# The value product of a channel mix: from native fp32 to three fp32r products of halves

## The chip, the cores and the metric

The kernel runs on one core of a Trainium2 chip. A core has five engines with instruction queues of their own: TensorE (PE in the profile, with its weight loads as PEld), VectorE (DVE), ScalarE (ACT), GpSimd (POOL) and SyncE (SP, which here only starts DMAs). Each runs its queue strictly in the order in which the program wrote it, and they meet through semaphores. The metric is the device time of one execution in microseconds.

## The reference

An input `x` of 4096 tokens by 256 is normalised, and two branches of it are added to `x`. One is an RWKV layer (time mix, then channel mix), the other a mixture of eight experts of which each token takes two. The change touches the channel mix alone:

```
h  = layer_norm(x1); hh = time_shift(h)
kk = (h*cm_mk + hh*(1-cm_mk)) @ Wkey.T      # 256 -> 1024
kv = silu(kk) @ Wval.T                      # 1024 -> 256, the "value product" of this document
sr = sigmoid((h*cm_mr + hh*(1-cm_mr)) @ Wcr.T)
x1 = x1 + sr * kv
```

## The kernel before, in words

The tokens are worked off in NB = 8 blocks of BT = 512. Features lie on the 128 partitions and tokens along the free dimension, so most operands are 128x512 or 128x1024 (two chunks of 256 features). The whole is a software pipeline written out by hand: after a prologue, a loop over p (called a pass here) holds for each engine the list of what it does, and in pass p four blocks are under way: n = p+1 (time mix products), a = p (output product and second norm), c = p-1 (channel mix: gate, keys, values), f = p-2 (finish), and e = p-1, the expert whose weights are being split. Nothing but these lists and the semaphores sets the order. Pass 1 is written out in the prologue; passes 2 to 8 are the loop; then follows the expert stage with 71 tiles, each of one "up" and one "down" product, with a scatter-add of its result to memory by POOL.

What the change and the prediction speak of:

- **Products of halves** (`product`, line 1462). The input is split into a high part of type fp32r, which ACT writes by a Copy (`high`), and a low part, which DVE writes as the difference (`low`, line 1092). The weights lie as `whi` and `wlo`. Each product is then three matmuls: high by high, high weights by low, low weights by high.
- **The key side.** `keys(c, q)` for q = 0..7 makes 128 of the 1024 keys in one of two PSUM banks (6 and 7, in turn); `key(c, q)` on ACT applies Silu to it into `sk` (line 716).
- **The value product** `values(c, q)` (line 1551): two matmuls, 128x128 weights by `sk`, in native fp32, summed over q in PSUM banks 0 and 1. `sk` is a ring of eight buffers.
- `gates(c)` on ACT makes tanh of the gate product into `tc` (line 707). `gated(f)` on DVE (line 1189) multiplies it with the value sum into `uu`. `gated_turn(f)` on PE (line 1530) transposes `uu`, and `finished(f)` on DVE (line 1195) adds it.
- `out_product(a)` (line 1510) needs `received(n)` of the pass before (line 1150), and `residual(a)` on DVE (line 1164) needs `out_product(a)`. `second_spread(a)` comes next, then POOL's `mix_root`, ACT's `second_norm` and PE's `second_turn`.
- The routing of the experts is small DVE work (`route_pick`, `route_gain`, `route_bases`, `route_slots`, `route_experts`, `route_rows`, `early_scales`), spread over the passes; POOL scatters 64 columns of slots in passes 4 to 6, and `table_in` on ACT reads them back.
- `expert_squares(e)`, `expert_sums(e)`, `expert_top`, `expert_scale`, `expert_high` and `expert_low` (lines 724, 1561, 1201, 738, 1222) scale and split an expert's weights.

The head of a pass on PE before: `out_product(a)`, `gate_product(c)`, `gated_turn(f)`, `first_turn(n)`, then the keys. On DVE: `gated(f)`, `residual(a)`, `second_spread(a)`, `finished(f)`.

Of the kernel before, what the change touches and what calls it, by code (L numbers as in the profile page):

```python
# [15 lines left out]
P = 128  # L16
# [41 lines left out]
def build(nc, x, vecs, gate, wmix, wexp, out):  # L58
    ctx = ExitStack()
    with ctx:  # L60
# [98 lines left out]
        uu = tensor("uu", [P, HC, BT], F32)  # L159
        SK = 8  # L160
        sk = [tensor(f"sk{u}", [P, BT], F32) for u in range(SK)]
# [28 lines left out]
        wval = tensor("wval", [P, KQ * H], F32)  # L190
# [84 lines left out]
        m_kk, m_sk, m_val = Signal("m_kk"), Signal("m_sk"), Signal("m_val")  # L275
        wv_ld = D("wv_ld")
# [53 lines left out]
        def _(sp):  # L330
# [30 lines left out]
            sp.dma_start(out[T:T + P, :], av[:, 0, 0:H]).then_inc(*o_zero.one)  # L361
            norm_io(2)
# [211 lines left out]
        def _(act):  # L574
# [128 lines left out]
            def gates(b):  # L703

                act.wait_ge(*m_cr.at(b + 1))
                need(act, m_u, b)
# [10 lines left out]

            def expert_squares(e):
# [3 lines left out]
                if e == 0:  # L722
                    act.wait_ge(*wst_lo.at(2))
# [3 lines left out]
            def x_act(i):  # L727
# [4 lines left out]
                act.activation(xs[i % XR][:, 0:H], xg[i % GR][:], ACT.Copy, scale=XS).then_inc(*e_xhi.one)  # L732

# [9 lines left out]
            norm_turned(0)  # L743
            gate_out(0)
            high_k(0)
# [3 lines left out]
            norm_turned(1)  # L749
            high_r(0)  # L750
            weightings(0)
            gate_out(1)
            first_norm(1)
            norm_turned(2)
            logits(0)
            receptance(0)
            norm_turned(3)
            logits(1)
            gate_out(2)
# [5 lines left out]
            logits(3)  # L765
            norm_turned(5)
            high_k(1)
            turned(1, h2t, 0, LG2, LB2)
            gate_out(4)
            norm_turned(6)  # L770
            high_v(1)
            high_r(1)
            deltas(1)
            gate_out(5)
            weightings(1)
            logits(4)
            norm_turned(7)
            gate_out(6)
            logits(5)
            receptance(1)  # L780
            high_cr(0)
            logits(6)
            gate_out(7)
            expert_squares(0)
            logits(7)
            first_norm(2)
            high_ck(0)
            gates(0)
            key(0, 0)
            turned(0, ht, 2, LG1, LB1)  # L790
            key(0, 1)
            second_norm(1)
            high_k(2)
            key(0, 2)
            high_v(2)
            expert_high(0, 0)
            high_r(2)
            key(0, 3)
            turned(1, h2t, 1, LG2, LB2)
            deltas(2)  # L800
            key(0, 4)
            expert_high(0, 1)
            zero_slots()
            key(0, 5)
            key(0, 6)
            high_cr(1)
            weightings(2)
# [4 lines left out]
            key(0, 7)  # L812

            for p in range(2, NB + 2):
                n, a, c, e = p + 1, p, p - 1, p - 1
                if there(n):
                    first_norm(n)
                if there(c):
                    gates(c)
                    key(c, 0)  # L820
                if there(n):
                    turned(0, ht, n, LG1, LB1)
                if there(c):
                    key(c, 1)
                if there(e):
                    expert_squares(e)
                if there(c):
                    key(c, 2)
                if there(n):
                    high_v(n)  # L830
                    high_k(n)
                if p == 3:
                    counts_out()
                if p in (1, 2):
                    route_exp(p - 1)
                if there(c):
                    key(c, 3)
                if there(a):
                    second_norm(a)
                if there(c):  # L840
                    key(c, 4)
# [915 lines left out]
```

## Time and profile before

| what | value |
|---|---|
| median of three runs | 710.09 us (709.11 to 712.04) |
| the profiled execution | 711.2 us |
| its span, first to last instruction | 709.4 us |
| mean granted TensorE clock | 0.989 |
| busy: PE, DVE, ACT, POOL | 665.9, 432.6, 391.5, 308.8 us |

The profiled execution is 1.8 us longer than its span, and 1.1 us over the median. The start lasts until about 73 us, passes 1 to 8 until about 405 us, and the expert stage until the end.

### The profile page before, as it was taken

The page shows a single profiled execution, that of the slowest core. Times are in us where ns is not written, and L with a number is a line of the kernel's source. Part 1 is how long each engine was busy: PE and PEld are TensorE (multiplying, and loading weights), DVE is VectorE, ACT ScalarE, POOL GpSimd, SP SyncE. Part 2 cuts the span into 40 slices and gives each one's busy share as a digit, 9 for nine tenths or more (in the row PEclk, how much of TensorE's full clock was granted, in tenths as well). Part 3 has the DMA queues.
Part 4 walks back from the last instruction along what each step waited for, and adds up shares of the span by engine and source line. Part 5 has one row for each costly group of instructions (what it writes and reads, how often), then busy time and mean ns, then how long its engine had stood idle before and what let it go on. Part 6 is the DMA issues. An engine that isn't in the chain of part 4 may idle for free.

```text
span 709.4 us, 11553 instructions
## 1 busy us (share of the span) xinstructions
PE 665.9 (94%) x3274; PEld 422.7 (60%) x3275; DVE 432.6 (61%) x763; ACT 391.5 (55%) x617; POOL 308.8 (44%) x293
## 2 busy tenths in 40 slices
PE   2899999999999999999999999899999999999992
PEld 1455676667767676676666545455556565555562
DVE  6899698786878858857485354344444444444530
ACT  3556865875748757386453244445545454554541
POOL 6442000000006877673321016556666667666643
PEclk9999999999999999999999999999999999999996
DMA  9633104215051250524249998999999999999974
GB/s 317 239 120 110 70 32 158 82 49 219 2 207 60 81 189 2 207 61 182 56 93 336 419 224 143 141 159 168 159 162 169 156 166 167 161 168 146 187 118 59
DMA packets 155866, 105.36 MB, mean 149 GB/s; under 512 B 119504, under 2 KB 148432, under 8 KB 154544
## 3 DMA queue, kind: packets, MB, share of 16 engines
q1 hardware_dynamic: 139856, 86.03, 45.4%
q0 software_dynamic: 15680, 18.69, 18.4%
q8 instruction: 19, 0.31, 0.2%
q14 instruction: 23, 0.19, 0.1%
q10 hardware_dynamic: 288, 0.15, 0.1%
HBM read 47.93 MB, written 28.97 MB: 108 GB/s over the span
## 4 chain that ended last, share of the span: by engine, by line
PE 77%; DVE 7%; DMA 6%; ACT 5%; issue 3%; POOL 1%; POOLq 0%; ACTq 0%; DVEq 0%
PE ps L1689 22%; PE ps L1462 21%; PE ps L1551 12%; PE ps L1700 11%; DMA out<-yb,slot_to 5%; PE ps L1510 4%; PE ps L1424 2%; PE ps L1440 2%; PE ps L1561 1%; PE ps L1530 1%; DVE flo L1092 1%; POOL out L552 1%; DVE ew L1222 1%; ACT ht L648 1%; ACT squares L724 1%
## 5 line engine op out<-in xcount | busy, mean ns | idle before, releaser
L1689 PE MATMUL ps<-ew,xt 128*128 x852 | 195.1, 379 | 0.0
L552 POOL DMA_INDIRECT out<-yb,slot_to x71 | 112.7, 1587 | 135.4 <-DMA out<-yb,slot_to 78.0
L1689 PEld LDWEIGHTS ps<-ew,xt 128*128 128x128 f16 x852 | 83.3, 98 | 86.4 <-issue 0.8
L1399 DVE SCALAR_TENSOR_TENSOR hh<-ps,gsc,sa 128x512 f32<-128x512 f32 x71 | 53.3, 750 | 130.0 <-ACT sa L875 126.2
L1551 PE MATMUL ps<-sk,wval 128*128 128x512 f32 x256 | 114.9, 592 | 0.0
L1700 PE MATMUL ps<-ew,htr 128*128 x852 | 106.0, 274 | 9.2 <-issue 6.2
L875 ACT ACTIVATE sa<-ps,unx 128x512 f32<-128x512 f32 x71 | 48.8, 687 | 115.9 <-PE ps L1689 115.8
L1700 PEld LDWEIGHTS ps<-ew,htr 128*128 128x128 f16 x852 | 79.9, 98 | 43.0 <-issue 27.9
L507 POOL DMA_INDIRECT slot_scratch<-pay,slot x64 | 78.5, 1227 | 23.7 <-issue 19.5
L537 POOL DMA_INDIRECT xg<-xn_scratch,slot_from x71 | 73.6, 1037 | 34.0 <-DVE xs L1254 22.6
L1551 PEld LDWEIGHTS ps<-sk,wval 128*128 128x128 f32 x256 | 47.7, 190 | 49.1 <-issue 46.0
L491 POOL TENSOR_SCALAR rstd<-mv 128x4 f32<-128x4 f32 x8 | 2.0, 252 | 168.4 <-DVE mv L1175 168.4
L1462 PE MATMUL ps<-chi,whi 128*128 128x512 f32 x160 | 69.8, 436 | 0.8 <-ACT tc L707 0.7
L1405 DVE TENSOR_TENSOR hs<-hh,hs 128x512 f16<-128x512 f32 x71 | 49.5, 697 | 27.6 <-ACT hs L882 27.0
L882 ACT ACTIVATE hs<-hh 128x512 f16<-128x512 f32 x71 | 44.7, 629 | 38.6 <-DVE hh L1399 37.1
L1462 PE MATMUL ps<-chi,wlo 128*128 128x512 f32 x160 | 63.2, 395 | 0.0
L1462 PE MATMUL ps<-clo,whi 128*128 128x512 f32 x160 | 63.1, 394 | 0.0
L716 ACT ACTIVATE sk<-ps 128x512 f32<-128x512 f32 x64 | 37.4, 600 | 30.0 <-PE ps L1462 30.0
L1462 PE MATMUL ps<-fhi,whi 128*128 128x512 f32 x96 | 40.7, 424 | 4.0 <-DVE flo L1092 3.9
L1462 PE MATMUL ps<-fhi,wlo 128*128 128x512 f32 x96 | 38.0, 396 | 0.0
L1462 PE MATMUL ps<-flo,whi 128*128 128x512 f32 x96 | 38.0, 396 | 0.0
L1462 PEld LDWEIGHTS ps<-chi,whi 128*128 128x128 f32 x160 | 30.1, 188 | 10.9 <-issue 2.8
(186 smaller groups left out, 961.7 us busy)
## 6 DMA issues: line engine op xcount, KB each, us to landing
stage<-wexp_in SPq DMA_DIRECT2D x8, 1536.0 KB, 9.8
ew_scratch<-ew SPq DMA_DIRECT2D x14, 768.0 KB, 6.1
ew<-ew_scratch SPq DMA_DIRECT2D x14, 768.0 KB, 13.2
x<-x_in SPq DMA_DIRECT2D x8, 512.0 KB, 6.5
xx<-x_in SPq DMA_DIRECT2D x8, 512.0 KB, 4.4
out<-xx SPq DMA_DIRECT2D x8, 512.0 KB, 3.0
xn_scratch<-xq SPq DMA_DIRECT2D x6, 512.0 KB, 3.1
xn<-xn_scratch SPq DMA_DIRECT2D x6, 512.0 KB, 4.3
```

Source lines behind the costliest of these rows:

```text
L507: pool.indirect_dma_start(out=slot_d, out_offset=rows_of(slot, i), in_=pay[:, 2 * i:2 * i + 2], in_offset=None).then_inc(*r_sc.one)
L537: pool.indirect_dma_start(out=xg[i % GR][:], out_offset=None, in_=xn_d, in_offset=rows_of(slot_from, i)).then_inc(*e_g[i % GR].one)
L552: pool.indirect_dma_start(out=out, out_offset=rows_of(slot_to, i), in_=yb[i % YR][:], in_offset=None, compute_op=ALU.add).then_inc(*e_add[ ...
L716: act.activation(sk[n % SK][:], ps[:, 6 + q % 2, :], ACT.Silu).then_inc(*m_sk.one)
L875: act.activation(sa[i % 2][:], ps[:, UP[i % 2][0], :], ACT.Silu, scale=unx[:, i:i + 1]).then_inc(*e_sa.one)
L882: act.activation(hs[i % 2][:, 0:F], hh[i % 2][:], ACT.Copy).then_inc(*e_hhi.one)
L1399: dve.scalar_tensor_tensor(hh[i % 2][:], ps[:, UP[i % 2][1], :], gsc[:, i:i + 1], sa[i % 2][:], ALU.mult, ALU.mult).then_inc(*e_h.one)
L1405: dve.tensor_tensor(hs[i % 2][:, F:2 * F], hh[i % 2][:], hs[i % 2][:, 0:F], ALU.subtract).then_inc(*e_hlo.one)
L1462: last = pe.matmul(ps[:, bank, :], ww[:, a:a + P], t[:, c, :], start=(c == 0 and i == 0), stop=(c == HC - 1 and i == 2))
L1551: last = pe.matmul(ps[:, m, :], wval[:, a:a + P], sk[(KQ * c + q) % SK][:], start=(q == 0), stop=(q == KQ - 1))
L1689: last = pe.matmul(ps[:, bank, :], xt[v % XR][:, t, :], ew[:, bass.ds(off + (part + w + c * F), F)], start=(c == 0 and n == 0), stop=(c == ...
L1700: last = pe.matmul(ps[:, DOWN[v % 4], 0:H], htr[v % HR][:, t, :], ew[:, bass.ds(off + (part + W2 + k * H), H)], start=(k == 0 and n == 0), ...
```

## The change

The value product is made of halves too. ACT copies each finished `sk` into an fp32r tile `skh` (`key_high`), DVE writes the difference `skl` (`key_low`), and `values` issues three fp32r matmuls per output bank where it issued one native fp32 matmul. `wval` becomes fp32r: it is loaded into `stage_b` after the weights of the first product, copied by ACT (`value_high`), and DVE writes its low half into three pieces (`value_low`), two of them in holes of `whi` and `wlo`. The ring of `sk` falls from eight to four, and a tile of the ring shares its memory with `skl` (the split is in place). `uu` is gone: `gated` overwrites `tc`, so `gates` of the next block must wait for the transposes of `gated_turn` instead of for `gated`. The lists of PE, ACT and DVE are written anew; in a pass `out_product(a)` now stands behind `gate_product(c)` and `gated_turn(f)`.

```diff
-        SK = 8
-        sk = [tensor(f"sk{u}", [P, BT], F32) for u in range(SK)]
+        SK = 4
+        sk_at = here()
+        skl, skh = ([tensor(f"{n}{u}", [P, BT], F32R) for u in range(SK)] for n in ("skl", "skh"))
+        sk = [tensor_at(f"sk{u}", [P, BT], F32, sk_at + 4 * BT * u) for u in range(SK)]
...
-            sp.dma_start(wval[:], wmix[:, WSPLIT:WALL]).then_inc(*wv_ld.one)
             for g in range(3, NB):
                 norm_io(g)
+                if g == VG:
+                    sp.wait_ge(*wst_lo.at(2))
+                    sp.dma_start(stage_b[:, 0:KQ * H], wmix[:, WSPLIT:WALL]).then_inc(*wr_ld.one)
...
+            def value_high():
+                act.wait_ge(*wr_ld.at(1))
+                act.activation(wval[:], stage_b[:, 0:KQ * H], ACT.Copy).then_inc(*wr_hi.one)
...
             def gates(b):
                 act.wait_ge(*m_cr.at(b + 1))
-                need(act, m_u, b)
+                need(act, m_utp, b)
...
+            def key_high(b, q):
+                n = KQ * b + q
+                act.wait_ge(*m_sk.at(n + 1))
+                act.activation(skh[n % SK][:], sk[n % SK][:], ACT.Copy).then_inc(*m_skh.one)
...
             def expert_squares(e):
...
                 if e == 0:
-                    act.wait_ge(*wst_lo.at(2))
+                    act.wait_ge(*wr_lo.at(1))
...
+            def value_low():
+                dve.wait_ge(*wr_hi.at(1))
+                n = KQ * H // 4
+                for a, t in ((0, vlo_ab[0]), (n, vlo_ab[1]), (2 * n, vlo_d)):
+                    b = a + (n if a < 2 * n else 2 * n)
+                    last = dve.tensor_tensor(t[:], stage_b[:, a:b], wval[:, a:b].bitcast(F32), ALU.subtract)
+                last.then_inc(*wr_lo.one)
+
+            def key_low(c, q):
+                n = KQ * c + q
+                dve.wait_ge(*m_skh.at(n + 1))
+                dve.tensor_tensor(skl[n % SK][:], sk[n % SK][:], skh[n % SK][:].bitcast(F32),
+                                  ALU.subtract).then_inc(*m_skl.one)
...
-                dve.scalar_tensor_tensor(uu[:], tc[:], 1.0, ps[:, 0:2, :], ALU.add, ALU.mult).then_inc(*m_u.one)
+                dve.scalar_tensor_tensor(tc[:], tc[:], 1.0, ps[:, 0:2, :], ALU.add, ALU.mult).then_inc(*m_u.one)
...
-                pe.wait_ge(*m_sk.at(KQ * c + q + 1))
+                if (c, q) == (0, 0):
+                    pe.wait_ge(*wr_lo.at(1))
+                pe.wait_ge(*m_skl.at(KQ * c + q + 1))
+                r = (KQ * c + q) % SK
+                low = vlo_ab[q // 2][:, q % 2 * H:(q % 2 + 1) * H] if q < 4 else vlo_d[:, (q - 4) * H:(q - 3) * H]
                 for m in range(HC):
-                    a = q * H + m * P
-                    last = pe.matmul(ps[:, m, :], wval[:, a:a + P], sk[(KQ * c + q) % SK][:],
-                                     start=(q == 0), stop=(q == KQ - 1))
+                    a, b = m * P, q * H + m * P
+                    for i, (w, t) in enumerate(((wval[:, b:b + P], skh), (wval[:, b:b + P], skl), (low[:, a:a + P], skh))):
+                        last = pe.matmul(ps[:, m, :], w, t[r][:], start=(q == 0 and i == 0),
+                                         stop=(q == KQ - 1 and i == 2))
```

The new lists of a pass, by the names above (small items left out):

```
PE:  gate_product(c) gated_turn(f) out_product(a) keys 0 first_turn(n) keys 1,2,3 values 0 expert_sums(e)
     keys 4 values 1 second_turn(a) key_product(n) keys 5 values 2 keys 6 value_product(n) values 3
     keys 7 receptance_product(n) values 4,5,6,7
DVE: gated(f) [p=3 route_gain; p=5 route_experts; p=2 route_pick, route_both, route_gain; p=7 route_rows;
     p=4 route_slots] residual(a) finished(f) second_spread(a) shift_one(n) key_low 0 mix_k(n)
     [p=3 route_bases] mix_v(n) key_low 1 expert_top low(MK) expert_scale mix_r(n) [p=7 early_scales]
     low(MV) key_low 2 shift_two(a) key_low 3 expert_low 0 mix_cr(a) key_low 4 expert_low 1 low(CMR)
     low(MR) key_low 5,6 mix_ck(a) expert_low 2 weighted(n) key_low 7 summed(a) received(n) low_ck(a)
ACT: gates(c) first_norm(n) key 0 key_high 0 turned(n) key 1 expert_squares(e) key_high 1 key 2 high_k(n)
     second_norm(a) high_v(n) key 3 key_high 2 expert_high 0 turned(a) key 4 key_high 3 expert_high 1,2
     key_high 4 deltas(n) high_cr(a) high_r(n) key 5,6 key_high 5,6 weightings(n) key 7
     [p=6 table_in] key_high 7 receptance(n) high_ck(a)
```

In the prologue `mix_k(0)` and `low(MK, 0)` now stand ahead of `mix_v(0)` and `norm_out(2)` on DVE, `high_k(0)` ahead of `gate_out(0)` on ACT, `value_low()` between `mix_ck(0)` and `low_ck(0)`, and `route_pick(0)` between `residual(1)` and `second_spread(1)`.

## Rows read from the trace of the kernel before

**Rows 1.** Windows by pass: bounds:length, then busy us (instructions) of PE, PEld, DVE, ACT, POOL
```profile
73.60:117.50 43.90, 43.52 (x173) 29.67 (x174) 35.25 (x54) 33.72 (x46) 1.66 (x4) 1.00 0.08 27
...
206.20:249.60 43.40, 43.40 (x181) 30.71 (x181) 34.61 (x56) 29.28 (x38) 26.58 (x24) 1.00 0.32 118
249.60:294.70 45.10, 43.58 (x181) 30.29 (x180) 34.60 (x58) 27.60 (x35) 35.11 (x32) 1.00 0.26 85
294.70:339.20 44.50, 43.64 (x180) 30.60 (x180) 30.65 (x43) 28.78 (x38) 22.28 (x22) 1.00 0.43 157
...
405.50:690.00 284.50, 277.45 (x1664) 158.99 (x1662) 126.03 (x209) 137.28 (x274) 166.99 (x127) 1.00 0.98 165
```

**Rows 2.** The chain that ended last: start us, length us, what, count
```profile
25.19 7.15 PE ps L1462 x24
...
117.47 3.45 PE ps L1510 x16
...
162.17 3.45 PE ps L1510 x16
...
199.31 6.87 PE ps L1551 x16
206.17 3.45 PE ps L1510 x16
209.63 2.80 PE ps L1462 x12
212.43 0.87 PE ps L1530 x8
...
228.58 9.68 PE ps L1462 x42
...
379.11 5.82 PE ps L1462 x24
...
405.54 2.59 PE ps L1689 x12
```

**Rows 3.** Groups by shape: count, busy us and mean ns of one, idle before
```profile
L1551 PE MATMUL ps<-sk,wval 128*128 128x512 f32 x256 | 114.9, 592 | 0.0
...
L1405 DVE TENSOR_TENSOR hs<-hh,hs 128x512 f16<-128x512 f32 x71 | 49.5, 697 | 27.6 <-ACT hs L882 27.0 <-issue 0.3
...
L1092 DVE TENSOR_TENSOR clo<-mixf_vc,chi 128x1024 fp32r<-128x1024 f32 x16 | 19.5, 1219 | 3.9 <-ACT chi L657 3.9
...
L882 ACT ACTIVATE hs<-hh 128x512 f16<-128x512 f32 x71 | 44.7, 629 | 38.6 <-DVE hh L1399 37.1 <-DMA htr<-hs 1.5
...
L581 ACT ACTIVATE whi<-stage_b 128x2560 fp32r<-128x2560 f32 x1 | 2.3, 2319 | 0.0
```

**Rows 4.** DVE at the head of pass 2: start us, us, instruction, idle before
```profile
117.58 1.22 DVE L1189 SCALAR_TENSOR_TENSOR uu<-tc,ps 128x1024 f32<-128x1024 f32 x1 [1.60 <-PE ps L1551]
118.71 0.41 DVE L977 TENSOR_REDUCE m<-sheet 128x32 f32<-128x256 f32 x1
...
122.82 1.22 DVE L1164 TENSOR_TENSOR xn<-ps,xn 128x1024 f32<-128x1024 f32 x1
```

**Rows 5.** DVE in pass 3: the first operation of route_bases, the first behind it
```profile
183.44 0.27 DVE L1011 MEMSET ones<- 128x256 f32 x1
...
187.72 1.22 DVE L1092 TENSOR_TENSOR flo<-mixf_vc,fhi 128x1024 fp32r<-128x1024 f32 x1
```

**Rows 6.** DVE in pass 7
```profile
343.00 1.23 DVE L1164 TENSOR_TENSOR xn<-ps,xn 128x1024 f32<-128x1024 f32 x1 [1.55 <-PE ps L1510]
...
355.83 0.96 DVE L1201 TENSOR_REDUCE big<-ps 128x3 f32<-128x768 f32 x1 [7.95 <-PE ps L1561]
...
375.49 1.23 DVE L1092 TENSOR_TENSOR clo<-mixf_vc,chi 128x1024 fp32r<-128x1024 f32 x1
```

**Rows 7.** DVE in the prologue
```profile
23.82 1.23 DVE L1092 TENSOR_TENSOR flo<-mixf_kr,fhi 128x1024 fp32r<-128x1024 f32 x1 [2.12 <-ACT fhi L657]
...
74.11 1.42 DVE L1086 SCALAR_TENSOR_TENSOR mixf_vc<-dif,vec,h2t 128x512 f32<-128x512 f32 x2
```

More of the change, by code:

```diff
@@ L818, in _ @@
                 if there(c):
-                    gates(c)
                     key(c, 0)
+                    key_high(c, 0)
                 if there(n):
@@ L845, in _ @@
                     turned(1, h2t, a, LG2, LB2)
+                if there(c):
+                    key(c, 4)
+                    key_high(c, 3)
+                if there(e):
+                    expert_high(e, 1)
+                    expert_high(e, 2)
+                if there(c):
+                    key_high(c, 4)
+                if p == NB - 1:
+                    first_high()
                 if there(n):
                     deltas(n)
+                if there(a):
+                    high_cr(a)
+                if there(n):
                     high_r(n)
@@ L1264, in _ @@
             shift_one(0)
+            mix_k(0)
             mix_v(0)
-            mix_k(0)
+            low(MK, 0, flo[0], fhi[0])
             norm_out(2)
-            low(MK, 0, flo[0], fhi[0])
             norm_spread(3)
@@ L1329, in _ @@
                     gated(f)
+                if p == 3:
+                    route_gain(1)
+                if p == 5:
+                    route_experts()
+                if p == 2:
+                    route_pick(1)
+                    route_both()
+                if p == NB:
+                    late_scales()
+                if p == 2:
+                    route_gain(0)
                 if p == NB - 1:
                     route_rows()
-                if p == 2:
-                    route_pick(1)
-                if p == NB:
-                    late_scales()
+                if p == 4:
+                    route_slots()
                 if there(a):
                     residual(a)
-                    second_spread(a)
-                if p == 3:
-                    route_gain(1)
                 if there(f):
                     finished(f)
-                if p == 2:
-                    route_both()
-                    route_gain(0)
-                if p == 4:
-                    route_slots()
+                if there(a):
+                    second_spread(a)
                 if there(n):
                     shift_one(n)
+                if there(c):
+                    key_low(c, 0)
+                if there(n):
+                    mix_k(n)
+                if p == 3:
+                    route_bases()
+                if there(n):
                     mix_v(n)
-                    mix_k(n)
-                    low(MK, n, flo[0], fhi[0])
+                if there(c):
+                    key_low(c, 1)
                 if there(e):
@@ L1625, in _ @@
                 n, a, c, f, e = p + 1, p, p - 1, p - 2, p - 1
-                if there(a):
-                    out_product(a)
                 if there(c):
```

271 lines of the change are left out of this document (155 added, 116 removed).

## The prediction

> **What bounds the kernel now.** I read first the busy times of the windows that begin with each pass's output product [rows 1]. In passes 1 to 6 PE is busy 43.4 to 43.6 us of 43.4 to 45.1, at full granted clock, so PE's own work sets the pass, and what other engines wait for costs nothing. Then the chain that ended last [rows 2]: from 25 us to 405 us it runs almost only over PE's products, and behind that over the expert tiles, which the change does not touch (PE busy 277.5 of 284.5 us there). Third, the other two engines that the change loads. DVE is busy 35.3 us in pass 1, 34.6 in passes 4 and 5, and 30.7 in pass 6, where it has no routing work; ACT has 27.6 to 33.7 [rows 1]. So DVE has 9 to 14 us of room in a pass, and the question is whether that room can be used by a queue in strict order.
>
> **PE, the gain.** A native value product is recorded as two matmuls: 256 records for 128 products, 114.9 us busy [rows 3]. Back to back, 16 records take 6.87 us: 0.429 each, 0.859 a product. The fp32r products run 42 matmuls in 9.68 us, 0.2305 each, weight load included [rows 2]; three are 0.692. That is 0.167 less for each of 128 products: 2.68 us in each of eight passes, 21.4 us in all. The tiles, weights and PSUM targets have the shapes of the fp32r products that are there, so I take their pace without a range; below I keep only what the queues may lose.
>
> The Trainium skill (FP8 and Floating Point Precision, TensorE Precision Notes) says that true fp32 takes four passes through the array, and (TensorE: Matmul & The Clock Gate, Back-to-back issue gap) that a warm matmul of N columns is issued every N/2.4 + 2.5 ns, so 216 ns for 512. Four such passes are 0.863 us, and the trace agrees with 0.859. Three would be 0.647, and the sum would be an estimated 27.6 us by the pages; here the trace does not agree, an fp32r matmul takes 0.2305, and I go by the row.
>
> **What is added to DVE and ACT.** Each pass gets eight `key_low` on DVE, 128x512. The nearest rows are a subtraction of the same size that writes f16, 0.697 us, and the one of 128x1024 to fp32r, 1.219 [rows 3]. Half of the latter is 0.61, the lower end, for instructions that overlap; 0.70 is the upper. Eight are 4.9 to 5.6; I take 5.1. ACT gets eight `key_high`; the Copy of this size is 0.629 [rows 3], so at most 5.0 us, which makes ACT 33 to 38 us of a pass of 41: it stays below the others. The weights of `values` cost once 1.9 us on ACT (2320 ns for 2560 columns scaled to 2048 [rows 3]) and on DVE 0.70 + 0.70 + 1.22 = 2.6. The 1 MB load of the weights is now issued behind the sixth normalised block on SP; it is wanted only at about 64 us and I count it as nothing. If it came late, ACT's queue (`gate_out(6)`, `high_cr(0)`) would stand behind it.
>
> **What the new order does to DVE.** In the new lists `gated_turn(f)` and then `out_product(a)` stand between DVE's `gated(f)` and `residual(a)`. So from the end of `gated` DVE must idle for 0.87 + 3.45 [rows 2] plus about 0.2 of semaphores: 4.5 us in each pass, unless routing work stands in that gap. Hence DVE's shortest cycle without routing is 30.65 [rows 1] + 5.1 + 4.5 = 40.3, and PE's is 43.6 - 2.7 = 40.9. These are level. I followed the queues through one pass with the row durations: `second_turn`, each `values(c, q)` and each bank of keys finds its input ready, by 0.1 to 3 us. The gate product (2.80 us [rows 2]) just hides `low_ck(a)` and `gated(f)`. For the misses of such a tight fit I add 0.6 a pass. A pass is then 41.5 where the gap absorbs the routing.
>
> - Pass 2: `route_pick(1)` takes 122.82 - 118.71 = 4.1 us [rows 4], the four small operations of `route_both` and `route_gain(0)` at the same 0.4 each 1.6; 5.7 in a gap of 4.5 is 1.2 too much: 42.7.
> - Pass 3: `route_bases`, 187.72 - 183.44 = 4.3 us [rows 5], stands outside the gap. DVE needs 40.3 + 4.3 = 44.6, and `values 1` finds no `key_low 1`; with the 0.6: 45.2.
> - Passes 4 and 5: `route_slots` and `route_experts` are in the gap. They are 34.6 - 30.65 = 4.0 us [rows 1], so absorbed: 41.5 each. Pass 6: 41.5.
>
> Passes 2 to 6 sum to 212.4. Before they went from 117.47 [rows 2] to 339.20 [rows 1], 221.7 us: 9.3 us gained of the 13.4 that PE's work alone would give.
>
> **Pass 1.** `value_low` stands ahead of `low_ck(0)`. DVE ends `mix_ck(0)` at 75.5 [rows 7]; from there to the end of `gated(0)` at 118.8 [rows 4] it had 35.3 of work [rows 1]. New: 35.3 + 2.6 + 5.1 = 43.0, with 2 us of waits for the first second norm, whose chain (residual, now `route_pick(0)`, spread, POOL) stands before `second_turn(1)`: 120.5. Then the turn and the output product, 124.9. The old head of pass 2 ended at 117.47 + 3.45 + 2.80 + 0.87 = 124.6. So pass 1 gains nothing: a loss of 0.3.
>
> **Start.** `key_product(0)` began at 25.19 [rows 2], behind a low part for which DVE had waited 2.12 us [rows 7]. With `mix_k(0)` first and the rest behind it that product can start some 3 us earlier. DVE is nearly full in the rest of the prologue, so I let 2 of them survive; the ends are 0 and 3.
>
> **Pass 7.** No block n, but `early_scales` in the middle of DVE's list. DVE went from `residual` at 343.0 to the end of `low_ck` at 376.7: 33.7 us, of which 8 were one wait for `expert_sums` [rows 6]. New: 25.7 + 5.1, and that wait shrinks to about 2.5, since only 24 matmuls of keys, six of a value product (6.9 us together) and the sums precede it: 33.3. Behind it come `gated` (1.2) and the turn (0.9) before the last keys, which in the old order had partly been done: keys of block 7 start 35.4 us after the head. Before, it was 379.11 - 346.6 = 32.5 [rows 2] (head: 339.24 + 3.72 + 2.8 + 0.9). A loss of 2.9.
>
> **Pass 8** is PE alone, 379.11 to 405.54 [rows 2], and gains the whole 2.7.
>
> **Expert stage.** Its tiles move with the start. The expert weights are loaded from the end of `low_ck(7)` on, at 376.7 before [rows 6], 29 us ahead of the first tile; pass 8 shortens that lead by 2.7 at most: nothing.
>
> **Sum.** -2.0 + 0.3 - 9.3 + 2.9 - 2.7 = -10.8. The profiled execution took 711.2 (span 709.4 and 1.8 around it); it would be 700.4. It was 1.1 above the median of 710.1, so the median becomes 699.3. This case, 695 to 704, has 0.50.
>
> **Rivals.**
>
> - *PE keeps all it gains.* The orders hide `route_bases` and `value_low` better than my walk through the queues, and the waits on PE of before (1.5 us in pass 5, 0.9 in pass 6 [rows 1]) go too. For it: DVE's sum fits in every pass but 1, 3 and 7. Against: in these three it does not fit by any order with the gap of 4.5. Time: 710.1 - 21.4, with 2 for start and waits: 687 to 694, say 690. Chance 0.20.
> - *DVE sets more passes.* `key_low` costs 0.70 and its waits for ACT are not hidden, 2 us more in each of five passes: 709 less 2, 704 to 709, centre 707. For it: with 40.3 against 40.9 each small wait counts. Chance 0.17.
> - *Slower: DVE's idle time does not shrink.* Before, DVE idled 45.1 - 34.6 = 10.5 us in pass 5 [rows 1], and all of it was waits for PE and ACT. If 9 us of that stayed, a pass would be 34.6 + 5.1 + 9 = 48.7, 4 us more than before, times six: 734. The point that decides: idle of more than 44 - 34.6 - 5.1 = 4.3 us beside routing, or more than 8 where there is none. Against: most of that idle was DVE ahead of a slower PE. Chance 0.10 for slower than 713, nearly all of it at 714 to 725.
> - *Nothing done:* the fp32r value matmuls run at the native pace, or at a lower granted clock after PE's stalls. The granted clock is 1.00 in every pass [rows 1], though there PE had hardly a wait. 0.03, at about 710.
>
> **How the numbers follow.** Likeliest: 699.3 us. A measurement of this kernel tells 0.5%, 3.5 us, from no change (the three runs span 2.9). Below 706.5 lie the first case, the first rival, and a third of the second: with rounding 0.78 faster. Within 0.5%: 0.12. Slower: 0.10. The range for 8 in 10 takes in most of the first rival and most of the second: 689 to 708.
>
> **What would show it.** `values` at 0.23 a matmul and PE busy down by 21 us to some 645: the gain is there. DVE busy up by 44 us, to 476. Output products of passes 2 to 6 at a spacing of 41 to 42.5, but 45 in pass 3; PE waiting for `skl` there and in pass 7, 3 to 4 us each; `second_turn(1)` waiting in pass 1. The first expert product at about 395 instead of 405.5, and the expert stage as long as before. The prediction is wrong if passes 1, 3 or 7 shrink like the others (too high), or if passes 4 to 6 stay above 43 (too low), or if the prologue moves by more than 3 us either way.

## The result: slower by 0.7%, and the profile after

The changed kernel took 715.41 us (median of nine runs, 713.89 to 717.76) beside 711.18 us (708.18 to 712.97) for the kernel before on the same chip: a ratio of 1.0072, 95% interval 1.005 to 1.0094. The forecast was 699.3 us, faster. The profiled execution took 713.9 us, its span is 712.1 us.

I read the windows by pass first, as in [rows 1]. This is the changed kernel, cut at the starts of its output products 1 to 7 and of the first expert product. The columns are bounds and length; busy us (instructions) of PE, PEld, DVE, ACT and POOL; granted clock of PE; DMA share; GB/s.

```profile
74.40:122.20 47.80, 45.01 (x210) 35.75 (x209) 44.02 (x70) 37.46 (x51) 2.54 (x4) 1.00 0.13 47
122.20:163.40 41.20, 40.91 (x198) 33.52 (x197) 39.57 (x62) 36.11 (x49) 3.73 (x4) 1.00 0.30 104
163.40:207.60 44.20, 41.56 (x200) 33.59 (x199) 39.77 (x68) 35.09 (x48) 3.71 (x4) 1.00 0.27 102
207.60:248.60 41.00, 40.97 (x199) 33.59 (x198) 39.10 (x67) 33.13 (x46) 27.57 (x20) 1.00 0.33 116
248.60:289.60 41.00, 40.92 (x199) 33.52 (x198) 37.40 (x61) 33.18 (x46) 33.60 (x28) 1.00 0.33 114
289.60:342.90 53.30, 42.74 (x199) 34.38 (x198) 36.11 (x55) 33.24 (x46) 34.98 (x29) 0.94 0.37 132
342.90:407.10 64.20, 58.87 (x262) 46.83 (x261) 45.82 (x101) 37.84 (x55) 13.64 (x14) 0.95 0.69 212
```

Passes 2, 4 and 5 shrank to 41.0 to 41.2 us, as hoped. Pass 6, which should have been like them, took 53.3, and the granted clock fell to 0.94 in it. The output product now stands 3.7 us later in its pass (behind the gate product and the turn), which makes pass 1 longer in this table and the last stretch shorter, beside [rows 1].

The page of the profile names the place at once: POOL's scatters (L514) hold 12% of the chain that ended last, and in the kernel before none of them stood on it. The chain by engine and by line:

```profile
PE 55%; POOL 15%; DVE 10%; DMA 7%; issue 7%; ACT 4%; POOLq 0%; ACTq 0%; DVEq 0%
PE ps L1786 22%; POOL slot_scratch L514 12%; PE ps L1797 11%; PE ps L1553 10%; PE ps L1647 7%; DMA out<-yb,slot_to 5%; PE ps L1601 2%; PE ps L1515 1%; PE ps L1531 1%; DMA htr<-hs 1%; DVE mixf_vc L1144 1%; POOL out L559 1%; POOL rstd L503 1%; PE ps L1621 1%; DVE skl L1006 1%
```

The end of pass 6 on all engines shows how: start, length, what, and in brackets the idle time before it and what ended it.

```profile
331.09 0.96 POOL L514 DMA_INDIRECT slot_scratch<-pay,slot  x1 [0.31 <-issue]
334.60 0.33 ACTq L616 DMA_DIRECT2D tabs<-slot_scratch  x1
334.97 0.63 ACT L733 ACTIVATE skh<-sk 128x512 fp32r<-128x512 f32 x1 [9.86 <-DMA slot_scratch<-pay,slot]
...
335.63 0.69 DVE L1006 TENSOR_TENSOR skl<-sk,skh 128x512 fp32r<-128x512 f32 x1 [9.61 <-ACT skh L733]
...
336.38 0.79 PE L1647 MATMUL ps<-skh,wval 128*128 128x512 f32 x1 [8.99 <-DVE skl L1006]
...
336.97 0.63 PE L1647 MATMUL ps<-skl,wval 128*128 128x512 f32 x1
```

Read it from the top. POOL issues the last of its 64 scatters at 331.1. ACT's queue holds `table_in` (L616), which waits until all have landed, 334.6. Behind it in the same queue stands `key_high(5,7)`, for which DVE's `key_low(5,7)` waits, and for that PE's last value product, 9 us. The last row shows a second price: a matmul behind the wait lasts 0.63 instead of 0.39.

The new work by itself is what the rows of before had promised. Groups of the changed kernel by shape (count, busy us, mean ns of one, idle before):

```profile
L1006 DVE TENSOR_TENSOR skl<-sk,skh 128x512 fp32r<-128x512 f32 x64 | 43.3, 687 | 20.8 <-ACT skh L733 20.3
L733 ACT ACTIVATE skh<-sk 128x512 fp32r<-128x512 f32 x64 | 39.3, 630 | 10.3 <-DMA slot_scratch<-pay,slot 9.9
L514 POOL DMA_INDIRECT slot_scratch<-pay,slot x64 | 85.9, 1343 | 19.6 <-issue 19.6
```

### The profile page after: what moved, and what is told of

Read it like the earlier page. It is cut to its first block, busy times and chain, and to the rows that moved or that the text cites. A ratio compares the mean times of both kernels' runs of the same rounds, so it can differ in the third digit from the quotient of the medians.

```text
span 712.1 us, 11947 instructions
## 1 busy us (share of the span) xinstructions
PE 650.8 (91%) x3402; PEld 450.3 (63%) x3403; DVE 470.8 (66%) x830; ACT 430.7 (60%) x684; POOL 326.6 (46%) x293
## 4 chain that ended last, share of the span: by engine, by line
PE 55%; POOL 15%; DVE 10%; DMA 7%; issue 7%; ACT 4%; POOLq 0%; ACTq 0%; DVEq 0%
PE ps L1786 22%; POOL slot_scratch L514 12%; PE ps L1797 11%; PE ps L1553 10%; PE ps L1647 7%; DMA out<-yb,slot_to 5%; PE ps L1601 2%; PE ps L1515 1%; PE ps L1531 1%; DMA htr<-hs 1%; DVE mixf_vc L1144 1%; POOL out L559 1%; POOL rstd L503 1%; PE ps L1621 1%; DVE skl L1006 1%
## 5 line engine op out<-in xcount | busy, mean ns | idle before, releaser
L1490 DVE SCALAR_TENSOR_TENSOR hh<-ps,gsc,sa 128x512 f32<-128x512 f32 x71 | 53.3, 751 | 127.8 <-ACT sa L917 120.4
L514 POOL DMA_INDIRECT slot_scratch<-pay,slot x64 | 85.9, 1343 | 19.6 <-issue 19.6
L544 POOL DMA_INDIRECT xg<-xn_scratch,slot_from x71 | 75.6, 1065 | 35.2 <-DVE xs L1311 23.8
L498 POOL TENSOR_SCALAR rstd<-mv 128x4 f32<-128x4 f32 x8 | 6.8, 845 | 157.7 <-DVE mv L1233 157.5
L924 ACT ACTIVATE hs<-hh 128x512 f16<-128x512 f32 x71 | 44.7, 630 | 41.7 <-DVE hh L1490 36.0
L1553 PE MATMUL ps<-chi,whi 128*128 128x512 f32 x160 | 66.4, 415 | 1.9 <-ACT tc L718 1.3
L1647 PE MATMUL ps<-skh,wval 128*128 128x512 f32 x128 | 52.4, 410 | 14.5 <-DVE skl L1006 14.4
L1006 DVE TENSOR_TENSOR skl<-sk,skh 128x512 fp32r<-128x512 f32 x64 | 43.3, 687 | 20.8 <-ACT skh L733 20.3
L1647 PE MATMUL ps<-skl,wval 128*128 128x512 f32 x128 | 51.6, 403 | 0.0
L733 ACT ACTIVATE skh<-sk 128x512 fp32r<-128x512 f32 x64 | 39.3, 630 | 10.3 <-DMA slot_scratch<-pay,slot 9.9
L1647 PEld LDWEIGHTS ps<-skh,wval 128*128 128x128 f32 x128 | 24.7, 193 | 22.6 <-DVE skl L1006 17.1
## 6 DMA issues: line engine op xcount, KB each, us to landing
ew<-ew_scratch SPq DMA_DIRECT2D x14, 768.0 KB, 13.5
```

The lines of the kernel that those rows point to most:

```text
L514: pool.indirect_dma_start(out=slot_d, out_offset=rows_of(slot, i), in_=pay[:, 2 * i:2 * i + 2], in_offset=None).then_inc(*r_sc.one)
L544: pool.indirect_dma_start(out=xg[i % GR][:], out_offset=None, in_=xn_d, in_offset=rows_of(slot_from, i)).then_inc(*e_g[i % GR].one)
L924: act.activation(hs[i % 2][:, 0:F], hh[i % 2][:], ACT.Copy).then_inc(*e_hhi.one)
L1006: dve.tensor_tensor(skl[n % SK][:], sk[n % SK][:], skh[n % SK][:].bitcast(F32), ALU.subtract).then_inc(*m_skl.one)
L1490: dve.scalar_tensor_tensor(hh[i % 2][:], ps[:, UP[i % 2][1], :], gsc[:, i:i + 1], sa[i % 2][:], ALU.mult, ALU.mult).then_inc(*e_h.one)
L1553: last = pe.matmul(ps[:, bank, :], ww[:, a:a + P], t[:, c, :], start=(c == 0 and i == 0), stop=(c == HC - 1 and i == 2))
```

## Experiments

Times are medians, and each ratio is to the kernel before, measured together with it (its median was 708.8 to 709.8). Experiments 1 to 4, 5 to 7, 8 to 10 and 11 ran on four different chips, so across these groups I compare ratios. "Spacing" is the distance between output products; of the changed kernel it is the lengths in the first fence.

**1. The table read moved.** Theory: pass 6 is set by POOL's scatters through `table_in` in ACT's queue. Rival: the split itself doesn't fit.

```diff
 # ACT
+                if p == NB - 1:
+                    table_in()            # behind key_high(c, 1)
...
-                if p == NB - 2:
-                    table_in()
 # DVE
-                if p == NB - 1:
-                    route_rows()          # ahead of residual(a)
...
+                if p == NB - 1:
+                    route_rows()          # behind key_low(c, 1)
```

> The changed kernel, with the read-back of the slot table (table_in on ACT) moved from the end of pass 6 into pass 7 behind key_high(c, 1), and its reader on DVE (route_rows) behind key_low(c, 1) of pass 7. Nothing else. Theory A (POOL's 64 scatters end at a time of their own, about 332 us, and ACT stands behind them in table_in with key_high 7 of pass 6 queued after it): the 9.0 us wait of PE for skl in pass 6 goes, the time falls by 8 to 10 us, to about 706, and the first expert tile starts at about 398. Theory B (DVE is full, so that the wait only moves): DVE's list ends at about the same time, the time falls by less than 3 us and PE waits as long elsewhere.

Measured: 704.56 us, ratio 0.9936 (0.9914 to 0.9958). Pass 6 fell from 53.3 to 42.7, and the other spacings stayed within 0.2 us:

```profile
288.90:331.60 42.70, 41.12 (x198) 33.44 (x197) 35.02 (x50) 33.13 (x46) 35.53 (x28) 1.00 0.42 153
331.60:396.00 64.40, 58.68 (x262) 46.79 (x260) 46.90 (x106) 37.85 (x55) 15.39 (x16) 0.95 0.68 210
```

One instruction in the wrong queue position had cost 10.6 us of pass 6 (9.6 us of the time, by the two ratios) and the sign of the result.

Pass 6 is still 1.7 us longer than passes 4 and 5, and this too is POOL's. PE waits there for `hn`, whose chain leads through `mix_root` (`rstd`) to the scatters ahead of it in POOL's queue. One row of PE, then two of POOL, which stand in the chain that ended last:

```profile
306.28 1.09 PE L1516 MATMUL ps<-id,hn 128*128 128x128 f32 x8 [1.56 <-ACT hn L647]
```

```profile
299.13 1.08 POOL L514 DMA_INDIRECT slot_scratch<-pay,slot  x1 [0.30 <-issue]
300.29 0.52 POOL L498 TENSOR_SCALAR rstd<-mv 128x4 f32<-128x4 f32 x1
```

**2. The new orders alone**, with the native product: no `key_high`, `key_low`, `value_high` or `value_low`.

```diff
-                    for i, (w, t) in enumerate(((wval[:, b:b + P], skh), (wval[:, b:b + P], skl), (low[:, a:a + P], skh))):
-                        last = pe.matmul(ps[:, m, :], w, t[r][:], ...)
+                    last = pe.matmul(ps[:, m, :], wval[:, b:b + P], sk[r][:], start=(q == 0), stop=(q == KQ - 1))
```

> The new lists of all engines and the ring of four, but the value product in native fp32 as before and no splits of keys or value weights. If the new lists cost something by themselves (DVE idle between gated and residual, table_in late in pass 6): 712 to 718, and a wait of PE in pass 6. If they are neutral: within 2 us of the kernel before, since PE has 44 us of work in a pass and DVE at most 36. Theory A expects POOL's scatters to end at nearly the same time as in the changed kernel, with passes 4 to 6 at 44 us, so at most 2 us of wait in table_in.

Measured: 716.8 us, ratio 1.0106 (1.0087 to 1.0125); spacings from pass 1 on 48.4, 43.6, 45.6, 43.5, 43.6, 46.4. So the new lists with the early table read are by themselves slower than the old ones. Here ACT waited 9.6 us for the scatters, where I had expected at most 2: the last began at 333.58, and `table_in` was released only at 339.73. But pass 6 is not where most of the loss lies. The last stretch took 68.6 us, beside 66.1 - 3.7 = 62.4 in the kernel before, with a wait of PE of 4.1 us for `sk` in it.

**3. No low half of the keys.** `key_low` is gone and PE multiplies `skh` a second time in its place; the kernel leaves out the low half of the gated keys.

```diff
             def key_low(c, q):
-                dve.tensor_tensor(skl[n % SK][:], sk[n % SK][:], skh[n % SK][:].bitcast(F32), ALU.subtract)
+                pass
...
-                pe.wait_ge(*m_skl.at(KQ * c + q + 1))
+                pe.wait_ge(*m_skh.at(KQ * c + q + 1))
...
-                    ... (wval[:, b:b + P], skh), (wval[:, b:b + P], skl), (low[:, a:a + P], skh)
+                    ... (wval[:, b:b + P], skh), (wval[:, b:b + P], skh), (low[:, a:a + P], skh)
```

> The changed kernel without any key_low on DVE: the second matmul of each value product reads skh in place of skl, so PE has the same work and the low half of the keys is left out. Theory A: passes 1, 3 and 7 get shorter by 2 to 4 us each, but the wait in pass 6 stays and takes up most of what passes 1 and 3 gave, because POOL's scatters still set its end: the time falls by 3 to 6 us only. Theory B: all of the excess was DVE's, and the time falls by 12 us or more, to 703 or less. If a busy DVE slows POOL, the mean scatter falls from 1.34 us towards 1.23.

Measured: 703.39 us, ratio 0.9912 (0.9891 to 0.9933); spacings 46.8, 41.0, 43.1, 41.0, 41.0, 48.1, and 64.2 for the last stretch. With 43.3 us of DVE work gone, passes 2, 4 and 5 did not change: DVE does not bind them. Pass 6 stayed at 48.1: most of its excess is not DVE's work. That it fell by 5.2 at all has its reason in experiment 5: the mean scatter went from 1343 to 1176 ns.

The time fell by 12.0 us (11.3 by the ratios). That is the size that theory B had, and not the 3 to 6 of theory A, though B's reason does not hold. The windows account for 7.5 us (pass 6 5.2, passes 1 and 3 1.0 and 1.1, pass 2 0.2), and 3.1 us lie in the expert stage, 301.9 beside 305.0. That stage took 300.6 to 305.0 us in the profiled executions of the kernels here, and no experiment says why.

The rest of pass 6 holds something that I had not looked for. The last scatter began at 320.45 and ended at 321.49, but ACT was released only at 327.27, 5.8 us later; in the changed kernel it was 2.6. A load of 1536 KB of expert weights (`stage`) was under way, issued at 317.66 and landed 9.4 us later. It was under way in experiments 2 and 5 as well, where the release came 5.2 and 3.7 us after the last scatter's end, and in the changed kernel. Whether it delays the scatters' landing no run tests.

**4. The halves in the old lists.** PE, ACT and DVE have their lists of before, with the new items set in. The core of it, for ACT and DVE in a pass (`+` marks what the lists of before did not have):

```diff
 # ACT: first_norm, gates, key 0, turned
+       key_high 0
         key 1, expert_squares
+       key_high 1
         key 2, high_v, high_k
+       key_high 2
 # DVE: shift_one
+       key_low 0
         mix_v, mix_k
+       key_low 1
         low(MK)
+       key_low 2
```

> The fp32r value product with its splits, but in the lists of the kernel before: each key_high is put one item behind its key, each key_low where its input is there, value_high behind weightings(1), value_low behind mix_ck(0). The output product is again at the head of the pass, and table_in stands ahead of high_cr(a) in pass 6. If the new lists are what cost the time: 695 to 705. If POOL's scatters and DVE's load set it whatever the lists: 712 to 722, with a wait of ACT for the scatters that is longer than the 2.7 us of before.

Measured: 750.75 us, ratio 1.0582 (1.0558 to 1.0605), spacings 58.8, 48.7, 48.1, 46.0, 50.5, 47.6. PE waited 22.9 us for `skl` in 14 waits and 11.7 for `av`. The product of halves needs the new lists, though alone (experiment 2) they cost time. It also is what my "slower" rival described, met in the old order instead of the new one. Neither of the two expectations (695 to 705, 712 to 722) came out. And this is one placing of the new items in the old lists; no other was run.

**5. A run of DVE instructions broken up**, in the changed kernel with its early table read.

```diff
                     low(CMR, a, clo[1], chi[1])
+                    mix_ck(a)
                     low(MR, n, flo[0], fhi[0])
+                    expert_low(e, 2)
                     key_low(c, 5)
                     key_low(c, 6)
-                    mix_ck(a)
-                    expert_low(e, 2)
```

> The changed kernel with its early table read, only the order of six DVE items changed: mix_ck and expert_low 2 now stand between low(CMR), low(MR) and key_low 5, 6, so no more than two differences of SBUF operands follow one another. Theory A, a scatter of POOL that is issued into a run of such differences is held until the run ends, and POOL's 64 scatters set pass 6: the three scatters of 4.36 us fall to 1.2 to 2.2, the sum of the scatters from 85.9 to 78 to 81 us, pass 6 from 53.3 to 47 to 50, and the time from 715.4 to 710 to 712. Rival B, the scatters are slow from memory traffic or their own descriptors: sum 85 to 87, pass 6 at 53, time at 714 to 717.

Measured: 713.08 us, ratio 1.0055 (1.0039 to 1.0071). The sum of the scatters fell from 85.9 to 82.6 and pass 6 to 50.9. Both are less than I had written down: the mechanism is there, its size was overrated. The last scatter began 4.4 us earlier in pass 6 than in the changed kernel (37.1 us into it beside 41.5), but landed later after its end, as said in experiment 3. Pass 3 gave 1.2 us back and the last stretch 2.0 (66.2). The time itself cannot be told from the changed kernel's: its ratio was 1.0072, and the intervals overlap. What the rows show stands in the last section.

**6. The late read in the kernel before.** The same move of `table_in` and `route_rows` as in experiment 1, in the old kernel.

> The kernel before (native product, old lists) with the same late table read: table_in in pass 7 behind key(6,1), route_rows behind it. It asks how much of the gain of the late read belongs to the new product. Theory A, PE was the bound before and the read delayed only ACT's high part of pass 6, by 2.7 us, of which PE saw 0.9: 708.5 to 710 us, no change that can be measured. Rival B, the read had cost the old kernel too: 705 to 707 us.

Measured: 709.14 us, ratio 0.999 (0.9979 to 1.0001). The early read had cost the old kernel nothing, as expected.

**7. Routing work moved (a miss).** On top of experiment 1: `route_pick(0)` back behind `second_spread(1)`; counts in pass 2 and `route_bases` at the head of pass 3; `early_scales` and `late_scales` in one block in pass 8, behind `key_low(7,3)`.

> On top of the late table read (704.6 us): route_pick(0) goes back behind second_spread(1) and mix_v(2); route_counts and counts_out move from pass 3 to pass 2, and route_bases moves to the head of pass 3 behind route_gain(1), where DVE waits for the turn and the output product; early_scales moves from pass 7 to pass 8, behind key_low(7,3). Theory A, a queue item between a producer and PE's next input is what each remaining wait is made of: pass 1 falls by 1.5 (47.8 to about 46.3), pass 3 from 44.2 to about 41.7, output product 7 to the first expert product by 4.0 (64.4 to about 60.4); in all 8 us less, 696 to 698 us. Rival B, DVE has no room anywhere and gives each back in the neighbour pass: pass 2 grows by 1 to 2, pass 8 by 4, and the time stays at 702 to 705.

Measured: 706.62 us, ratio 0.9959 (0.9946 to 0.9972), beside 0.9936 (0.9914 to 0.9958) in experiment 1: no gain, and more than either expectation had. The profiled execution was the slowest of the five, 709.5 us. Pass 3 fell to 41.9, but pass 1 grew to 51.4, pass 2 to 44.7 and the last stretch to 70.0. The blocks again stood in front of a `key_low`:

```profile
99.25 0.40 PE L1646 MATMUL ps<-skh,vlo_a 128*128 128x512 f32 x1
103.30 0.80 PE L1646 MATMUL ps<-skh,wval 128*128 128x512 f32 x1 [3.65 <-DVE skl L1007]
...
109.01 0.49 PE L1646 MATMUL ps<-skl,wval 128*128 128x512 f32 x1
109.34 0.39 PE L1646 MATMUL ps<-skh,vlo_b 128*128 128x512 f32 x1
```

`route_pick(0)` (4.6 us) now stood some 5 us ahead of `key_low(0,2)` and cost PE a wait of 3.65 us. Behind it twelve matmuls in a row were started 0.43 us apart, from 103.89 to 109.01, and only then 0.23 again. The scales cost one wait of 8.1 us in pass 8. In experiment 1 DVE had been idle for 64.4 - 46.9 = 17.5 us of the last stretch, which was true and not enough: idle time is usable only in pieces of the size in which it lies there.

**8. The same work, spread.** On top of experiment 1, with `route_pick(0)` left where the change has it.

```diff
 # PE, ACT: route_counts, counts_out in pass 2, behind keys(c, 1) and key(c, 1)
 # DVE
+                if p == 3: route_bases()          # at the head, behind route_gain(1)
-                if p == NB - 1: early_scales()
-                if p == NB: late_scales()
+                if p == NB: scales(0), scales(1)  # behind gated(f)
+                if p == NB: scales(2), scales(3)  # behind key_low(c, 0)
+                if p == NB: scales(4)             # behind key_low(c, 1)
+                if p == NB: scales(5)             # behind expert_scale(e)
+                if p == NB: scales(6)             # ahead of key_low(c, 3)
```

> On top of the late table read (704.6 us, passes 47.8, 41.2, 44.2, and 64.4 from output product 7 to the first expert product). route_pick(0) stays where the change put it. route_counts goes to pass 2, but behind keys 1 and not behind first_turn, route_bases to the head of pass 3, and the seven scales of pass 7 and the head of pass 8 are spread over pass 8, each in an idle stretch of DVE that the late-table trace shows there (2.0, 3.2, 1.0 and 1.6 us). Theory A, an item costs only where PE's next input is behind it: pass 2 stays at 41.2 to 42, pass 3 falls to 41.7, the last stretch to 58.5 to 60.5, since the wait of 4.5 us in pass 7 goes and with it the lower clock behind it; the time is 696 to 699 us. Rival B, DVE has no room in any of these passes: 702 to 706 us.

Measured: 696.63 us (696.1 to 698.54), ratio 0.9835 (0.9819 to 0.9851), as theory A had it. Its windows of pass 2, pass 3 and the last stretch:

```profile
121.60:163.50 41.90, 41.30 (x200) 33.55 (x199) 39.61 (x62) 36.70 (x50) 3.73 (x4) 1.00 0.29 103
163.50:205.30 41.80, 40.98 (x199) 33.54 (x198) 40.53 (x70) 34.47 (x47) 3.63 (x4) 1.00 0.31 116
...
330.00:390.80 60.80, 56.56 (x262) 44.58 (x260) 46.40 (x106) 37.75 (x55) 18.68 (x15) 1.00 0.74 233
```

Pass 3 gave 2.4 us for 0.7 in pass 2, the last stretch 3.6, and its granted clock went from 0.95 to 1.00. DVE's busy time in it is the same (46.90, 46.40): only the pieces lie elsewhere.

**9 and 10. The start.** On top of experiment 8: `high_r(0)` ahead of `norm_turned(2)` on ACT; and, in the other kernel, the old lists of PE, ACT and DVE up to the first gate product.

> The kernel with spread places, and in the start on ACT high_r(0) ahead of norm_turned(2). It asks why the start gained nothing though its first key product began 3.6 us earlier: at 28.8 us PE waits 1.9 us for the low part of the first receptance product, and the nine matmuls behind that wait take 0.43 us each instead of 0.23. Theory A: the wait and most of the slow stretch go, output product 1 starts 2 to 3.5 us earlier, and the time falls by as much. Rival B: PE then waits for the gate logits of the norm chain, and output product 1 starts within 0.7 us of where it did.

> The kernel with spread places, but with the lists of before on PE, ACT and DVE up to the first gate product (value_high behind weightings(1)). The prediction gave the new start 2.0 us. Theory A, the new start is worth nothing: output product 1 starts at 73 to 74.5 us as in both kernels, and the time is within 1 us of the kernel with spread places. Rival B, the new start gained its 2 us and value_high with the late load of the weights took them: output product 1 at 75.5 to 76.5 us, and the time 2 us longer.

Measured: 695.57 us, ratio 0.9811 (0.9798 to 0.9825), which experiment 8 cannot be told from; and 698.04 us, ratio 0.986 (0.9839 to 0.9881). Three waits of PE in the start of experiment 9 (output product 0 lies between the second and the third):

```profile
30.96 0.50 PE L1561 MATMUL ps<-fhi,whi 128*128 128x512 f32 x1 [0.66 <-DVE flo L1151]
37.44 1.88 PE L1539 MATMUL ps<-gt,gw 128*8 128x512 f32 x4 [0.77 <-ACT lgt L602]
49.21 1.09 PE L1523 MATMUL ps<-id,xq 128*128 128x128 f32 x8 [1.85 <-DVE xq L990]
```

Output product 0 began at 39.6 in experiments 8 and 9 (42.2 with the old start, experiment 10), output product 1 at 73.8, 73.8 and 74.4. (In the changed kernel itself output product 0 began at 41.7, beside 41.3 before.) What the new start wins by 40 us is returned in waits for the normalised blocks `xq` and their gates. Experiment 9 came out as rival B said. For experiment 10 theory A held at output product 1; the time is 1.4 us longer, which the intervals do not separate; pass 1 took 49.0 instead of 47.8.

**11. The native product in the lists of experiment 8.**

> The kernel with spread places and the native fp32 value product in it: key_high, key_low, value_high and value_low do nothing and values issues two native matmuls, everything else is as in the kernel with spread places (696.6 us). It measures the product alone in lists where no queue item stands in front of PE. Theory A, the product is worth its PE time, 8 times 2.68 = 21.4 us, less what the waits left in the start and pass 1 hide: 714 to 718 us, passes 4 to 6 at 43.6 instead of 41.0. Rival B, the order was worth more than the product and the native one gains from it too: 703 to 709 us.

Measured: 707.51 us, ratio 0.9968 (0.9955 to 0.998). Theory A missed by 7 us, and the time is in rival B's range. Passes 4 and 5 are as A said, 43.5 beside 41.0, but only there and in pass 2 (44.3 beside 41.9) is the product worth 2.4 to 2.5 us: from output product 1 to the first expert product the two profiles differ by 330.0 - 317.0 = 13.0 us, of 21.4 of PE work. Pass 1 keeps 0.6, pass 3 1.8, pass 6 0.8 (with the halves `second_turn` waits 1.6 there for ACT's `hn`), passes 7 and 8 together 2.3 of 5.4. In the expert stage the native kernel then was 1.9 us shorter. The product of halves in these lists is worth the difference of the ratios, 0.9968 - 0.9835, some 9.4 us.

## Why the prediction was wrong, point by point

The spans: 709.4 before, 698.6 predicted (10.8 less), 712.1 measured. The 13.5 us between them:

| term | predicted | measured | miss |
|---|---|---|---|
| start, output product 1 (73.5 before) | 71.5 | 74.4 | +2.9 |
| pass 1 to output product 2 | 47.9 | 47.8 | -0.1 |
| passes 2 to 5 | 42.7 45.2 41.5 41.5 | 41.2 44.2 41.0 41.0 | -3.5 |
| pass 6 | 41.5 | 53.3 | +11.8 |
| output product 7 to first expert product | 62.6 | 64.2 | +1.6 |
| expert stage (304.0 before) | 304.0 | 305.0 | +1.0 |

(All are rounded. 62.6 is the 66.1 of before less 3.7 for the later output product, plus the 0.2 net of the forecast's passes 7 and 8.)

**The step that failed** is "I followed the queues through one pass with the row durations: ... finds its input ready", with "pass 6: 41.5". I walked through a generic pass. Pass 6 has an item of its own, `table_in` on ACT, and I had priced neither it nor the 64 scatters of POOL that it waits for; POOL's queue was not in the walk at all. Experiment 1 shows the cause: moving this one wait took 10.6 of the 11.8 us away. The sign goes with it: 704.6 would have been a gain. The trace of before held the fact. There ACT waited for the same scatters, with only `high_cr`, `key` and `weightings` behind it, and the last scatter began at 326.15:

```profile
329.05 1.06 ACT L657 ACTIVATE chi<-mixf_vc 128x1024 fp32r<-128x1024 f32 x1 [2.73 <-DMA slot_scratch<-pay,slot]
```

POOL issues the scatters in blocks of 24, 24 and 16, each behind the `mix_root` of passes 4, 5 and 6. In the kernel before POOL had time to spare: ahead of `mix_root` it waited 1.4 us in pass 5 and 4.9 in pass 6 for the statistics `mv`. The second of these waits:

```profile
301.61 0.24 POOL L491 TENSOR_SCALAR rstd<-mv 128x4 f32<-128x4 f32 x1 [4.89 <-DVE mv L1175]
```

In the changed kernel it never waited there. Its last scatter ahead of that `mix_root`, and the `mix_root`:

```profile
299.78 1.08 POOL L514 DMA_INDIRECT slot_scratch<-pay,slot  x1 [0.31 <-issue]
300.93 0.51 POOL L498 TENSOR_SCALAR rstd<-mv 128x4 f32<-128x4 f32 x1
```

`mix_root` and the 24 scatters of pass 5 took 42.4 us (258.51 to 300.86), more than the pass of 41.0; before it was 40.5 in a pass of 45.3. So the last scatter began 41.5 us into pass 6 (331.09 - 289.57), where it had been 31.5 (326.15 - 294.68). Shorter passes alone do not do that: in experiment 3 they are as short, and without `key_low` it began after 33.4 us; in experiments 2 and 11, native product, after 34.2. Some 8 of the 10 us are thus what `key_low` does to the scatters (last section). The walk had neither this effect nor the queue that it acts on. The rows that I had shown gave a hint: POOL is busy 35.11 us in pass 5 [rows 1], more than DVE, and I looked only at "the other two engines that the change loads". No rival of mine held it; the one on the slower side put the cost on DVE's idle time, which the passes of 41.0 to 41.2 us refute for the new lists.

What stays open is the time from the last scatter's end to the release of `table_in`, 2.6 us in the changed kernel and up to 5.8 (experiment 3), which no run took apart.

**PE's gain** was right: 18 value matmuls start between 323.05 and 327.00, 0.232 apart, PE busy 650.8 (forecast 645; the lower clock of pass 6 and the last stretch is in it), 642.7 in experiment 8. By experiment 11 passes 4 and 5 win 2.5 us each, forecast 2.68. One reading of the prediction was loose: the Trainium skill (TensorE: Matmul & The Clock Gate, Back-to-back issue gap) gives N/2.4 + 2.5 ns for an isolated matmul and some 131 ns for a sustained stream of 512 columns, and I set the first against a stream. The sum went by the row, so nothing hangs on it.

**DVE and ACT's new work** was right: 687 and 630 ns, DVE busy 470.8 (forecast 476).

**The gap of DVE between `gated` and `residual`, and the 0.6 for misses**: too pessimistic. Passes 4 and 5 are PE's own 40.9. Pass 3 lost to `route_bases` as forecast, 44.2 beside 45.2, and experiment 8 removed it by using that very gap.

**Pass 1** was right to 0.1 us, with `second_turn(1)` waiting 1.6 us for ACT's `hn`, as named.

**The start** was mis-sized: the first product did begin 3.6 us earlier (21.59 in experiment 1, 25.19 in [rows 2]), but "I let 2 of them survive" had no row behind it. None survived: in experiments 8 to 10 output product 1 begins within 0.6 us whatever the order.

**Passes 7 and 8**: the wait for `skl` behind `early_scales` was forecast at 3 to 4 us and measured at 4.5 (experiment 1). What I missed is the lower granted clock that follows such a wait, 0.95 over the stretch. Experiment 8 took both away, 3.6 us in all, though PE then waited 2.3 us for `sk` in pass 7.

Two roundings of the prediction are off and change nothing: 120.5 + 0.87 + 3.45 is 124.8, and 0.50, 0.20 and a third of 0.17 make 0.76.

The forecast time, 699.3, is near what the change gives with the table read late and the routing work spread (696.6). That is in part luck: start and passes 2 to 5 were missed in opposite directions (+2.9, -3.5), and experiment 8 also removes losses of passes 3 and 7 that the forecast had counted in.

## What to carry to other kernels

When a hand-ordered pipeline gets shorter, redo the sum for every queue, and not only for those that get new instructions: here `mix_root` and 24 scatters on POOL, 42.4 us for a pass of 41.0. Ask too whether the new work slows an engine to which it gives nothing to do; the mean scatter went from 1227 to 1343 ns. For each new instruction, look at every wait ahead of it in its own queue, in every pass and above all in those with an item of their own. And before using an engine's idle time look at the size of its pieces: the same scales cost a wait of 8 us for `skl` as a block and none in five pieces.

## What the hardware showed that I had not expected

**POOL's scatters are held up by DVE.** A scatter takes 0.96 us while DVE is idle, and beside many of its instructions too. In the changed kernel three took 4.4 us. DVE and POOL there, in pass 4:

```profile
233.52 1.22 DVE L1150 TENSOR_TENSOR clo<-mixf_vc,chi 128x1024 fp32r<-128x1024 f32 x1
234.66 1.22 DVE L1150 TENSOR_TENSOR flo<-mixf_kr,fhi 128x1024 fp32r<-128x1024 f32 x1
235.79 1.29 DVE L1006 TENSOR_TENSOR skl<-sk,skh 128x512 fp32r<-128x512 f32 x2
237.00 1.41 DVE L1144 SCALAR_TENSOR_TENSOR mixf_vc<-dif,vec,h2t 128x512 f32<-128x512 f32 x2
```

```profile
233.55 4.36 POOL L514 DMA_INDIRECT slot_scratch<-pay,slot  x1 [0.30 <-issue]
```

The scatter began with the first difference and ended 0.91 us after the four had given way to `mix_ck`, at 237.00. In experiment 5, where `mix_ck` follows the first:

```profile
235.13 1.22 DVE L1150 TENSOR_TENSOR clo<-mixf_vc,chi 128x1024 fp32r<-128x1024 f32 x1
236.38 1.42 DVE L1144 SCALAR_TENSOR_TENSOR mixf_vc<-dif,vec,h2t 128x512 f32<-128x512 f32 x2
```

```profile
235.16 2.03 POOL L514 DMA_INDIRECT slot_scratch<-pay,slot  x1 [0.31 <-issue]
```

it ended 0.81 us after the first difference gave way to `mix_ck`, at 236.38. So `key_low` lengthened POOL's chain as well. The mean of a scatter, in the new lists: 1103 ns without the halves (experiment 2), 1176 without `key_low` (experiment 3), 1343 with all, 1379 with the late read. In the old lists the halves added little: 1227 before, 1259 in experiment 4. So it is where the differences stand, not only that they are there.

The Trainium skill (SBUF — State Buffer, Who interferes with whom) says that a DVE instruction with two SBUF inputs contends with a GpSimd instruction that reads SBUF, and that the order of issue decides who is held up. The traces agree only in part. The three scatters of 4.4 us were issued 0.02 to 0.03 us behind the start of such an instruction, and the hold lasted over four of them, not one. But that is not the rule: the scatter of 225.46 in the changed kernel, issued in the middle of a difference, took 1.50 us and ended 0.93 us after the `key_low` behind that difference had begun, and the one of 240.81, 0.04 us behind the start of `av<-av,rb`, which has two SBUF inputs as well, took 0.96. What sets the length of a hold stays open.

**A wait of PE can cost more than its length.** Twelve starts 0.43 us apart instead of 0.23 behind the 3.65 us of experiment 7 are 2.4 us more, at a lower granted clock; behind the 9 us of the changed kernel there were five. It is not the length alone: behind a wait of 1.9 us at 31 us the matmuls ran slow in experiment 1 and at full pace in experiment 8, in the same list. Of a stretch with such waits the profile shows it in the clock column, 0.94 and 0.95 here, 1.00 where the waits are gone.
